# A graph network's edge items: one product of 233 columns per tile, and the merge of an item one step later

## The edit

The attributes are loaded into columns 137 to 232 of `msg`, single buffered, in three parts, and stage 0 makes one product per tile of 233 columns in place of 96 and 137. The merge and the normalization of an item take place in the step after its sums, in the first two groups of that step; all later parts of the turn move with them. On ScalarE `rescale` is computed early in the next step. `S`'s transpose, the short index table and the hidden rows share space. The first sums of the next item wait until the merge has read the PSUM bank.

```diff
-EA_CUTS = {3: range(0, 9), 4: range(9, 18), 5: range(18, TILES)}
+EA_GROUPS = (range(0, 3), range(3, 5), range(5, NG))
+EA_CUTS = [range(GROUPS[g[0]][0], GROUPS[g[-1]][-1] + 1) for g in EA_GROUPS]
...
-        msg = sb("msg", [P, TILES, MSG])
+        msg = sb("msg", [P, TILES, MSG + D_EDGE])
...
             step(None, None, item(0, 0), None)
             step(item(0, 0), None, item(0, 1), None)
             step(item(0, 1), item(0, 0), item(1, 0), None)
-            step(item(1, 0), item(0, 1), item(1, 1), turned(0, 0))
+            step(item(1, 0), item(0, 1), item(1, 1), item(0, 0))
...
-            def load_attributes(ch, q, tiles):
+            def load_attributes(ch, tiles):
                 a, b = tiles[0], tiles[-1] + 1
-                sp.dma_start(ea[:, q, a:b, :].rearrange("p t f -> p (t f)"),
-                             edge_attr[bass.ds(ch, 1), :, a * D_EDGE:b * D_EDGE].rearrange("a p n -> (a p) n")).then_inc(ea_loaded[q], 16)
+                sp.dma_start(msg[:, a:b, MSG:MSG + D_EDGE],
+                             edge_attr[bass.ds(ch, 1), :, a * D_EDGE:b * D_EDGE].rearrange("a p (t f) -> (a p) t f", f=D_EDGE)).then_inc(ea_loaded, 16)
+
+            def next_attributes(k):
+                ch = chunk(k + 1)
+                sp.sem_inc(spacer, 1)
+                for m, tiles in enumerate(EA_CUTS):
+                    if m < len(EA_CUTS) - 1:
+                        sp.wait_ge(ea_read, k * (len(EA_CUTS) - 1) + (m + 1))
+                    else:
+                        sp.wait_ge(agg_done, k + 1)
+                    load_attributes(ch, tiles)
...
+                def store_merged(k, q):
+                    here, ahead = window(k - 1), window(k)
+                    sp.sem_inc(spacer, 1)
+                    sp.wait_ge(item_done, before + k)
+                    sp.dma_start(state[stage][bass.ds(here, P), :], st_new[:, 1 - q, 0:width]).then_inc(state_stored, 16)
+                    sp.wait_ge(state_stored, (before + k) * 16)
+                    sp.dma_start(st_old[:, q, 0:width], state[stage][bass.ds(ahead, P), :]).then_inc(state_loaded[q], 16)
...
-                    def attribute_sums(tiles):
-                        q, v, use = closes
-                        if tiles[0] == 0:
-                            pe.matmul(sums_ps, ones[:, :], zeros[:, :], start=True, stop=False)
-                            pe.wait_ge(ea_loaded[q], use * (16 * len(EA_CUTS)))
-                            pe.wait_ge(onehot_done[NG - 1], v * 2)
-                            pe.wait_ge(runs_done, v)
-                        for t in tiles:
-                            last = pe.matmul(ea_ps, S[:, q, t, :], ea[:, q, t, :], start=False, stop=False)
-                        last.then_inc(ea_read, 1)
-
                     def sums(g):
                         q, v, use = closes
+                        if g == 0 and stage == 0:
+                            pe.wait_ge(ea_loaded, v * (16 * len(EA_CUTS)))
                         pe.wait_ge(onehot_done[g], v * 2)
                         pe.wait_ge(msg_done[g], v + 2)
+                        to, width = (sums_ps, MSG + D_EDGE) if stage == 0 else (agg_ps, MSG)
                         for t in GROUPS[g]:
-                            last = pe.matmul(agg_ps, S[:, q, t, :], msg[:, t, :], start=t == 0 and stage > 0, stop=t == TILES - 1)
+                            last = pe.matmul(to, S[:, q, t, :], msg[:, t, 0:width], start=t == 0, stop=t == TILES - 1)
...
-                        if turned and g < 2:
-                            (turn_rows, turn_products)[g]()
                         if closes and g == 2:
                             close("max")
+                        if turned and g in (2, 3):
+                            (turn_rows, turn_products)[g - 2]()
                         if turned and closes and g == 3:
                             pe.wait_ge(n_copied, turned[1] + BLOCKS)
-                        if closes and stage == 0 and g in EA_CUTS:
-                            attribute_sums(EA_CUTS[g])
+                        elif merges and closes and g == 3:
+                            pe.wait_ge(item_done, merges[1])
...
                     if opens:
                         onehotT(opens, 2)
+                    if merges:
+                        rescales()
+                    if opens:
                         onehot(0)
+                        onehotT(opens, 3)
+                        onehot(1)
+                        onehotT(opens, 4)
                     if turned:
                         turn_hidden()
+                    if closes:
+                        alphas()
                     if opens:
-                        onehotT(opens, 3)
-                        onehot(1)
+                        onehotT(opens, 5)
+                        onehot(2)
                     if turned:
                         turn_copies()
...
                 for g in range(NG):
-                    if closes and g == 0:
-                        runs()
-                    if closes and g == 1:
-                        carries()
                     if opens:
                         add_transforms(g)
                         if g:
                             add_linear(g - 1)
+                    if merges and g == 1:
+                        new_state()
+                    if closes and g == 1:
+                        carries()
                     if closes and g == 2:
                         shift()
-                    if turned and g == 2:
+                    if turned and g == 5:
                         turn_logits()
                     if opens:
                         relu_att(g)
+                    if merges and g == 0:
+                        new_max()
                     if closes and g == 1:
                         maxima()
                     if opens:
...
                         sum_heads(g)
-                    if closes and g == NG - 1:
-                        new_max()
+                    if closes and g == 0:
+                        runs()
+                    if turned and g == 1:
+                        turn_norm()
...
-                if closes:
-                    new_state()
-                    if stage < LAYERS - 1:
-                        turn_norm()
```

More of the change, by code:

```diff
@@ L455, in item @@
                 return q, pairs * (2 * stage) + 2 * i + (q + 1), pairs * stage + i + 1
-            def turned(i, q):
-                return item(i, q) if stage < LAYERS - 1 else None
             step(None, None, item(0, 0), None)
@@ L462, in pipeline @@
             step(item(0, 1), item(0, 0), item(1, 0), None)
-            step(item(1, 0), item(0, 1), item(1, 1), turned(0, 0))
+            step(item(1, 0), item(0, 1), item(1, 1), item(0, 0))
             with eng.Fori(1, last_pair) as i:
[L465 to L468, removed]
-            if stage < LAYERS - 1:
-                step(None, None, None, turned(last_pair, 1))
+                step(item(i, 1), item(i, 0), item(i + 1, 0), item(i - 1, 1))
+                step(item(i + 1, 0), item(i, 1), item(i + 1, 1), item(i, 0))
+            step(item(last_pair, 1), item(last_pair, 0), None, item(last_pair - 1, 1))
+            step(None, item(last_pair, 1), None, item(last_pair, 0))
+            step(None, None, None, item(last_pair, 1))
         @block.sync
@@ L598, in _, with logits_made @@
                     load_window(windows[q], q, stage)
[L599 to L602, removed]
+                if first:
+                    ch = chunk(0)
+                    for tiles in EA_CUTS:
+                        load_attributes(ch, tiles)
                 sp.dma_start(st_old[:, 0, 0:ROW if first else ROW_L], state[stage][bass.ds(windows[0], P), :]).then_inc(state_loaded[0], 16)
-                def item_step(k, q, behind):
-                    here, ahead = window(k), window(k + 1)
+                width = ROW if first else ROW_L
+                def store_merged(k, q):
[5 more added lines that the diff above has]
+                    sp.dma_start(st_old[:, q, 0:width], state[stage][bass.ds(ahead, P), :]).then_inc(state_loaded[q], 16)
+                def logits_made(k):
                     sp.wait_ge(onehot_done[NG - 1], (before + k + 1) * 2)
@@ L610, in item_step @@
                     sp.sem_inc(spacer, 1)
+                def item_step(k, q, behind):
+                    logits_made(k)
                     load_item(k + 2, q, stage)
+                    if behind:
+                        store_merged(k, q)
+                    if first:
+                        next_attributes(k)
                     if turns and behind:
                         store_turned(k - 1, stage, before)
[L614 to L622, removed]
                 item_step(0, 0, False)
@@ L631, in _ @@
                     k = 2 * last_pair + q
-                    here = window(k)
-                    if q == 0:
-                        ahead = window(k + 1)
                     if turns:
[L636 to L639, removed]
```

(61 more changed lines are left out.)

46 lines of the change are left out of this document (18 added, 28 removed).

## The computation

```python
# per layer
e_feat = leaky_relu(xl[src] + xr[dst], 0.2)
logits = einsum('ehc,hc->eh', e_feat, att)          # 4, 4 and 1 heads
m = segment_max(logits, dst)
a = exp(logits - m[dst])
a = a / segment_sum(a, dst)[dst]
h = relu(ln(segment_sum(xl[src] * a[:, :, None], dst) + bias))
# once, from the edge attributes of 96 columns
sums = segment_sum(edge_attr, dst)
cnt  = segment_sum(ones, dst)
e_aggr = sums / maximum(cnt, 1)
```

## Baseline

| | before |
|---|---|
| time, median of 3 runs (lowest to highest) | 8522.77 us (8516.57 to 8523.01) |
| the profiled execution's own time | 8491.84 us |
| its span | 8489.9 us |
| TensorE busy, matmuls / weight loads | 4879.8 us (57%) / 4286.7 us (50%) |
| VectorE busy | 5222.4 us (62%) |
| ScalarE busy | 4307.0 us (51%) |
| GpSimd busy | 4740.8 us (56%) |
| mean granted clock of TensorE | 0.679 |
| DMA packets, bytes | 460163, 697.83 MB |
| chain that ended last | TensorE 33%, issue 27%, VectorE 22%, another core or an unknown queue 7%, ScalarE 6%, GpSimd 3%, DMA 2% |

### Its profile

One profiled execution on the slowest core, in us unless ns is written; L12 is line 12 of the kernel. 1 busy time (PEld: TensorE's weight loads), 2 busy tenths in 40 slices (PEclk: granted clock), 3 DMA queues, 4 the chain that ended last, 5 costly groups with the idle time before them and its releaser, 6 DMA issues.

```text
span 8489.9 us, 109176 instructions
## 1 busy us (share of the span) xinstructions
PE 4879.8 (57%) x24176; PEld 4286.7 (50%) x24176; DVE 5222.4 (62%) x16308; ACT 4307.0 (51%) x10681; POOL 4740.8 (56%) x4843
## 2 busy tenths in 40 slices
PE   4666666666666655555555555545555555544446
PEld 3565656565656544444444444444444444444444
DVE  5555565656565656766666667655555555555556
ACT  3444444444454545555555555545555555555546
POOL 3555555555555545666666666656666666666640
PEclk7666666666666666766767767666666666666666
DMA  5333333333333322322322323222222222222221
GB/s 147 94 100 91 96 97 97 97 96 97 96 98 95 98 67 74 79 76 76 77 75 77 82 77 78 76 66 72 77 71 71 72 72 72 76 73 72 72 61 50
DMA packets 460163, 697.83 MB, mean 82 GB/s; under 512 B 140781, under 2 KB 330019, under 8 KB 460101
## 3 DMA queue, kind: packets, MB, share of 16 engines
q0 software_dynamic: 154752, 327.15, 16.9%
q1 hardware_dynamic: 305349, 370.00, 14.2%
HBM read 638.95 MB, written 57.76 MB: 82 GB/s over the span
## 4 chain that ended last, share of the span: by engine, by line
PE 33%; issue 27%; DVE 22%; another core or an unknown queue 7%; ACT 6%; POOL 3%; DMA 2%; SPq 0%; DVEq 0%; ACTq 0%; POOLq 0%
PE PS L791 14%; PE PS L763 10%; PE PS L783 6%; DVE z L1186 3%; POOL xl_g L706 3%; DVE am L1193 3%; DVE msg L1285 2%; ACT distT L931 2%; ACT ST L936 2%; DVE relu_logit L1202 1%; ACT dist L906 1%; PE PS L749 1%; DMA xl_g<-xl_tab,edges 1%; DVE relu_logit L1205 1%
## 5 line engine op out<-in xcount | busy, mean ns | idle before, releaser
L706 POOL DMA_INDIRECT xl_g<-xl_tab,edges x4836 | 4740.0, 980 | 3485.8 <-DVE z L1186 1689.1
L763 PE MATMUL PS<-xr_w,ST 128*128 128x132 f32 x9672 | 2054.2, 373 | 2160.7 <-issue 1278.8
L763 PEld LDWEIGHTS PS<-xr_w,ST 128*128 128x128 f32 x9672 | 1778.9, 269 | 2455.4 <-issue 1735.2
L791 PE MATMUL PS<-msg,S 128*128 128x137 f32 x9672 | 1829.7, 352 | 936.8 <-issue 648.7
L791 PEld LDWEIGHTS PS<-msg,S 128*128 128x128 f32 x9672 | 1710.6, 257 | 1017.6 <-issue 1012.0
L1186 DVE TENSOR_TENSOR z<-PS,xl_g 128x528 f32<-128x528 f32 x1302 | 856.6, 658 | 1428.1 <-DMA xl_g<-xl_tab,edges 823.2
L906 ACT ACTIVATE dist<-node_row,neg_dst 128x128 f32<-128x128 f32 x4836 | 1534.5, 386 | 0.0
L931 ACT ACTIVATE distT<-dst_all,neg_node 128x512 f32<-128x512 int16 x1302 | 884.0, 679 | 1029.7 <-DVE neg_dst L1179 725.5
L909 ACT ACTIVATE S<-dist 128x512 f32<-128x512 f32 x1302 | 780.4, 599 | 839.9 <-remote 625.2
L1193 DVE SCALAR_TENSOR_TENSOR am<-z,att_relu 128x512 f32<-128x512 f32 x1302 | 860.8, 661 | 115.0 <-remote 94.1
L936 ACT ACTIVATE ST<-distT 128x512 f32<-128x512 f32 x1302 | 780.0, 599 | 42.6 <-ACT distT L931 1.4
(11 more groups left out here) (220 smaller groups left out, 3691.4 us busy)
## 6 DMA issues: line engine op xcount, KB each, us to landing
dst_all<-dst_short SPq DMA_DIRECT2D x186, 832.0 KB
xl_g<-xl_tab,edges POOLq DMA_INDIRECT x4836
ea<-edge_attr SPq DMA_DIRECT2D x124, 432.0 KB
ea<-edge_attr SPq DMA_DIRECT2D x62, 384.0 KB
xr_w<-xr_tab SPq DMA_DIRECT2D x186, 66.0 KB
dst_r<-dst_rows SPq DMA_DIRECT2D x186, 64.0 KB
node_row<-node_id SPq DMA_DIRECT2D x186, 64.0 KB
state<-t_new SPq DMA_DIRECT2D x126, 68.0 KB
```

The lines of the kernel that those rows point to most:

```text
L706: pool.indirect_dma_start(xl_g[:, q, t, :], None, xl_tab[stage][:, :], bass.IndirectOffsetOnAxis(idx[:, q, t:t + 1], 0))\
L763: last = pe.matmul(zp[(q + g) % 3][:, n, :], ST[:, t, :], xr_w[:, q, :], start=True, stop=True)
L791: last = pe.matmul(agg_ps, S[:, q, t, :], msg[:, t, :], start=t == 0 and stage > 0, stop=t == TILES - 1)
```

## Measured

New time over old: 0.9977, so close to no change.

The changed kernel took 8508.61 us (median; 8488.83 to 8523.05) and the kernel before 8525.23 us beside it: 0.9977 of the time, 95% interval 0.997 to 0.9985. That is 0.2% less where 5.8% less was forecast. Beside the kernel before on two other chips the changed kernel took 1.0014 and 0.9995 of its time, so the two kernels take the same time for practical purposes.

The account below looks back on a forecast made before the run. A loop through all engines, once per item, was taken as the bound. Gains of 4.0 us in stage 0 and 2 each in stages 1 and 2, over 62 items, gave 496 us, so about 8,030 us, between 7,760 and 8,320.

Parts of the forecast that it names:

- z of group 0 about 2 us after the last product instead of 7.: Step end, stages 0 and 1: z of group 0 waits only for its expansion on TensorE, saving 5 us per item.
- Much comes back ... I keep 2 us in each stage.: Normalization between z of groups 1 and 2 and copies delaying first sums return much of 5 us; 2 us per item kept.
- Stage 2: Last stage: 2 us per item expected to be gained, the same amount as kept from the moved merge in other stages.
- The joined product, 1.7 us of passes and 2 us of issue: Stage 0, per item: 52 passes at 211 instead of 244 ns save 1.7 us; 52 fewer loads and products save 2.
- The small attribute pieces, for which 1.7 us were taken off: Stage 0 attribute load in 384-byte pieces, 3328 per item, beside a DMA share of 0.36: costs 1.7 us per item.
- The way to a slower time: Small pieces delay gathers, normalization starves GpSimd: 2 us per item lost in stages 0 and 1, 8,770 us; slower 0.09.

Follow-up runs that it names:

- The same kernel: The changed kernel with stage 0's joined product split again into products of 96 and 137 columns: 0.9904 of the kernel before on one chip, 1.0116 on another.

## Review

### Why the prediction was wrong

**The main cause.** The forecast was about 8,030 us; the changed kernel took 8508.6 us beside 8525.2 us. The last sums of an item, which the merge and the next step wait for, ended 3.8 us later in stage 0 (43.2 for 39.4 us after z of group 0) and 9.3 us later in stage 1 (42.5 for 33.2). Against that stands what the shorter step end gave, 6.2 and 6.5 us; in stage 0 the rest is a gain, in stage 1 a loss. They ended later because they started behind the copies of the turned rows, which had moved from 5.7 to 21.1 us into the step in stage 1, and because, started so, they ran into a stretch in which TensorE starts one instruction every 0.70 us (the slow stretch). With the sums freed of those copies the last sum in stage 1 ended at 32.1 us and the kernel took 0.966 of the time before, the join of the products included. With one wait more, which starts the sums 5.2 us late again, the last sum ended at 42.0 us and the kernel took 1.069, in part because that wait delays the copies too.

That the late start makes the late end is shown by these two runs. What freeing the sums won back in time is small on the one chip where both can be compared: there stage 1 took 42.4 us per item with the sums behind the copies and 41.8 with them freed, as VectorE and ScalarE then waited for the late copies instead. So the loss goes back to the whole chain of the turned rows, which the move made 15 us later, and not to the sums alone.

**"z of group 0 about 2 us after the last product instead of 7."** This held: 1.8 us in stages 0 and 1, where the kernel before had 8.1 and 8.3.

**"Much comes back ... I keep 2 us in each stage."** Here the prediction failed. It named the right things (normalization between z of groups 1 and 2, copies that hold up the first sums) and gave them a price, 3 us, that came from no row. Stage 0 kept 2.5 us with the join in it, stage 1 lost 2.7, and stage 2 kept nothing. For stage 2, which has no normalization, the 2 us had no working at all. The forecast took the last product as a fixed point from which to count, while the change moved it. A count forward shows the late start: in the changed kernel the normalization of stage 1 takes until 14 us, the transpose, products and copies 7 more, which is 21, where the kernel before started its first sums at 15.6. The 52 passes without a break take about 10 us; the other 11 us until the last sum at 42.5 are breaks, most of them the slow stretch, which such a count would have missed.

**Stage 2.** It has no turned rows, so no copies to wait for. Its last sum ended 2.1 us earlier (33.8 for 35.9), and yet the time per item stayed at 41.2 us. One slow stretch moved behind the sums, into the expansion of the next item, and a second one came ahead of z of group 3 (17.7 us for 13.3): in one step VectorE went on only 5.9 us after the product that it waited for had ended. The first is seen in this step of the changed kernel (TensorE, stage 2):

```profile
6845.98 1.64 PE L796 MATMUL PS<-msg,S 128*128 128x137 f32 x12 [1.94 <-DVE msg L1305]
6848.66 0.93 PE L776 MATMUL PS<-xr_w,item_space 128*128 128x132 f32 x5 [1.04 <-issue]
6850.79 0.36 PE L776 MATMUL PS<-xr_w,item_space 128*128 128x132 f32 x1 [1.20 <-issue]
6852.97 0.38 PE L776 MATMUL PS<-xr_w,item_space 128*128 128x132 f32 x1 [1.82 <-issue]
6855.05 0.38 PE L776 MATMUL PS<-xr_w,item_space 128*128 128x132 f32 x1 [1.71 <-issue]
```

The eight passes from 6848.66 on, which take 2.1 us elsewhere in the step, took 6.8. Both are read from the trace; no run isolated either, so the cause of what stage 2 lost against the forecast is argued and not shown.

**The joined product, 1.7 us of passes and 2 us of issue.** These 3.7 us were somewhat low where the sums set the end: made alone, with the merge left where it was, the join brought stage 0 to 42.8 us per item, 4.6 less than the kernel before had on another chip, and the kernel to 8190.8 us, 0.966 of 8453.7 on its own chip. The last sum ended 4.3 us earlier. The split into passes and issue was not tested. Inside the change the join was worth only 1.4 us per item (8524.8 us joined, 8617.0 apart, on one chip).

**The small attribute pieces, for which 1.7 us were taken off.** Packets went from 460163 to 642690 and the DMA share of stage 0 from 0.36 to 0.41. VectorE's waits for the gathers ahead of z fell over the run from 823 to 408 us, and the join alone, with the same pieces, had its stage 0 at 42.8 us per item. No cost is to be seen; no run took the pieces alone.

**The way to a slower time** that the prediction gave, the normalization ahead of z of group 2 starving GpSimd, was half of the truth for stage 1: z of group 2 came at 14.2 instead of 8.7 us and z of group 6 2.1 us later. Putting the normalization behind group 2, with the sums freed, gave 132 us (8174.9 to 8043.1), though by the trace through earlier copies (27.8 for 31.9 us in stage 1) and not through an earlier z of group 6.

**What stays open.** Why the slow stretch comes. It comes about once per item in every kernel here, with a second stop of the kind in stage 2 of the changed kernel, holds TensorE, VectorE and ScalarE and spares GpSimd. It isn't the place of TensorE's code: 128 instructions put ahead of its loops changed no stage by over 0.1 us per item. Whether the recording of the profile has a part in it is not shown, since every run here has a recorded span and clock. Nor does it look like the fetching of instructions. The Trainium skill, page "Runtime: NRT & Kernel Launch", section "Instruction fetch mechanics", says that a taken branch to a target outside the window held in instruction memory forces a fetch of that page before execution goes on. The changed kernel's instruction queues show 61 packets in the whole run of 186 steps (62 in each stage), and none in the middle of a stage, so by the trace no such fetch stands behind a stretch of every step:

```profile
q8 instruction: 19, 0.31, 0.0%
q14 instruction: 42, 0.34, 0.0%
```

Also open is the exact price of the moved merge, as no pair of runs isolates it. On one chip stage 1, in which the join plays no part, took 41.0 us per item with the merge left in place and 42.4 with it moved, and stage 2 took 41.5 and 40.5. On other chips the changed kernel's stage 1 took 44.2 to 44.4 and its stage 2 41.1 to 41.5, so the size depends on the chip. What differs between the chips is not known. With the merge moved and the sums freed the kernel came out within 0.1% of the join alone (0.966 and 0.9664); only with the normalization later as well did it gain over it (0.9512).

### What to carry to other kernels

When work is moved out of the end of a step, follow everything that is chained to it (here normalization, transpose, products, copies, and a PSUM bank that is shared with the next sums) to its new time, and count the step forward from there; the saving at the old place can be lost again there. Give a late helper a PSUM bank apart from that of the accumulation it must not hold up. Where each step has a stretch that runs slowly for reasons of its own, see which work lies in it before and after: a start of the sums 5 us later ended them 10 us later here.

### What the runs showed of the hardware

- In most items of the changed kernel there is a stretch of 6 to 9 us in which TensorE starts one instruction every 0.70 us or a multiple of it, and VectorE and ScalarE sit idle and start again at the same instants, while GpSimd issues its gathers every 1.25 us. Why is not shown.
- At a granted clock of 1.00 (the upper of the two levels, 2.4 GHz) 16 fp32 passes of 233 columns took 3.32 us (208 ns each, in the kernel with the sums freed), against 124 ns for 137 columns and 120 ns for 96 (in the kernel before): the narrow ones cost almost the same, the wide one nearly as its columns say.
- The same kernel took 0.9904 of the kernel before on one chip and 1.0116 on another. Variants have to be compared on one chip.
